# A two-layer graph kernel: output groups written during the second layer, and the bias added by TensorE

## The diff under test

In layer two, 42 of the 49 groups are loaded, summed and stored within the loop over quads. Quad n shows a group if its turn (n // 4) has reached `SHOWS_FROM` of its place (n % 4). The last seven groups' x1 is loaded during the layer into buffers that are free by then, and stored after it. The bias enters `acc` between the layers by a product of a row of ones and the bias. A test counts, from the destinations, whether an edge of a quad falls in a group that is written before it; if so, or if the first layer needs more than one pass, layer two runs one pass more. The steps that move the windows stand at the start of a pass instead of its end. The semaphore of the gathered rows is split in two.

```diff
+SHOWS_FROM = (6, 20, 10, 20)
+SHOW_CUTS = tuple(sorted({*SHOWS_FROM, *CUTS}))
+def shows(s):
+    return s.live and s.least >= SHOWS_FROM[s.u]
 ...
+        last_x1 = [shown[:, r] for r in range(RING)]
+        last_x1 += [x_part[:, 2 * r:2 * r + 2].rearrange("p i t d -> p (i t d)") for r in range(2)]
+        last_x1 += [w0[:].rearrange("k p b o -> k (p b o)")]
+        SHOW_LOAD_LAG, SHOW_STORE_LAG = 6, 9
 ...
+            def show_loads(w):                                   # SyncE
+                if shows(w):
+                    if not w.fixed or w.turn > SHOWS_FROM[w.u]:
+                        sp.wait_ge(f_out[w.u], place_uses(w) * 16)
+                    sp.dma_start(dense[:, w.u], x1_dram[:, bass.ds(shown_before(w) * (NG * D), NG * D)]
+                                 ).then_inc(f_x1_in[w.u], 16)
+            def show_stores(w):
+                if shows(w):
+                    sp.wait_ge(f_sum, shown_before(w) + (1 + w.past * SHOWN))
+                    sp.dma_start(group_dram(out, shown_before(w)), tiles).then_inc(f_out[w.u], 16)
 ...
                     for j in range(NG // 2):                     # TensorE, between the layers
-                        mm = pe.matmul(loops(b)[:, j], hT_sb[:, b.u, j * P:j * P + P],
-                                       loopw[:].rearrange("k a o -> k (a o)"), start=True, stop=True)
+                        pe.matmul(loops(b)[:, j], hT_sb[:, b.u, j * P:j * P + P],
+                                  loopw[:].rearrange("k a o -> k (a o)"), start=True, stop=False)
+                        mm = pe.matmul(loops(b)[:, j], ones[:], bias[:].rearrange("k a o -> k (a o)"),
+                                       start=False, stop=True)
 ...
+                def show(w):                                     # VectorE, in layer two
+                    dve.wait_ge(L.added, w.count(each=T))
+                    dve.wait_ge(f_x1_in[w.u], (place_uses(w) + 1) * 16)
+                    dve.scalar_tensor_tensor(tiles, acc[:, bass.ds(shown_before(w) * (NG * D), NG * D)], 0.0, tiles,
+                                             ALU.max, ALU.add).then_inc(f_sum, 1)
 ...
                     if lm:
                         choose(picked, 1)
+                    if layer == 1 and shows(s.back(L.add_lag)):
+                        show(s.back(L.add_lag))
 ...
+            dve.wait_ge(reach_made, REACHES)                     # VectorE, at the start
+            done(dve.tensor_tensor(reach[:], span[0:1, 0], reach[:], ALU.subtract))
+            done(dve.tensor_reduce(widest[0:1], reach[:], AX.X, ALU.min))
+            done(dve.tensor_scalar(widest[0:1], widest[0:1], 0, None, ALU.is_lt))
+            done(dve.tensor_scalar(passes1[0:1], passes[0:1], 2, None, ALU.is_ge))
+            done(dve.tensor_tensor(passes1[0:1], passes1[0:1], widest[0:1], ALU.max))
+            done(dve.tensor_tensor(passes1[0:1], passes1[0:1], passes[0:1], ALU.add))
 ...
-            def last(s):                                         # VectorE, after layer two
-                    dve.tensor_tensor(part, part, bias[:].unsqueeze(1).broadcast_to([P, NG, D]),
-                                      ALU.add).then_inc(f_bias, 1)
 ...
-            pipeline(dve, GROUPS, 1, last)
+            for j, x1 in enumerate(last_x1):
+                columns = slice((SHOWN + j) * NG * D, (SHOWN + j + 1) * NG * D)
+                dve.scalar_tensor_tensor(x1, acc[:, columns], 0.0, x1, ALU.max, ALU.add).then_inc(l_sum, 1)
```

More of the change, by code:

```diff
@@ L74, in window, with shown_before @@
     return next(w for first, w in reversed(WINDOWS) if n >= first)
+def shows(s):
+    return s.live and s.least >= SHOWS_FROM[s.u]
+def shown_before(s):
+    if not isinstance(s.turn, int):
+        return sum((s.turn - f if s.least >= f else 0) + (u < s.u and s.least >= f) for u, f in enumerate(SHOWS_FROM))
+    return sum(max(0, s.turn - f + (u < s.u)) for u, f in enumerate(SHOWS_FROM))
 def pipeline(eng, total, lags, step, past=0, head=1, cuts=()):
@@ L168, in two_layer_rgcn @@
         loopw = sb("loopw", [P, 2, D])
-        bias = sb("bias", [P, D])
+        bias = sb("bias", [1, 2, D])
+        ones = sb("ones", [1, P])
+        reach = sb("reach", [1, ET], I32)
+        passes1 = sb("passes1", [P, 1], I32)
         idx = sb("idx", [P, RING, T], I32)
@@ L226, in __init__ @@
                 s.sel_in = [sem(f"sel_in{n}{i}") for i in range(RING)]
-                s.rows_in = [sem(f"rows_in{n}{i}") for i in range(RING)]
+                s.rows_in = [[sem(f"rows_in{n}{i}{h}") for h in range(2)] for i in range(RING)]
                 s.total_done = sem(f"total_done{n}")
@@ L277, in two_layer_rgcn @@
         f_x1_in = [sem(f"f_x1_in{i}") for i in range(RING)]
-        f_bias = sem("f_bias")
         f_sum = sem("f_sum")
         f_out = [sem(f"f_out{i}") for i in range(RING)]
+        l_x1_in = sem("l_x1_in")
+        l_sum = sem("l_sum")
+        l_out = sem("l_out")
+        reach_made = sem("reach_made")
         quads_by_window = [n for n, _ in WINDOWS] + [QUADS]
+        MOVES = 2 * len(WINDOWS)
         edge_tiles_by_window = [(T * n, T * quads_by_window[i + 1], w) for i, (n, w) in enumerate(WINDOWS)]
         acc_tiles = acc[:].rearrange("p (t d) -> p t d", d=D)
+        quads = [Step(n // RING, n % RING, QUADS) for n in range(QUADS)]
+        SHOWN = sum(shows(q) for q in quads)
+        shown_by_place = [sum(shows(q) for q in quads[u::RING]) for u in range(RING)]
+        assert GROUPS - SHOWN == len(last_x1)
+        lowest = [NG * shown_before(q) for q in quads]
+        REACHES = len(set(lowest))
         HT_LAG, ACC_LAG = 4, 6
+        SHOW_LOAD_LAG, SHOW_STORE_LAG = 6, 9
+        LAST_STORES = len(last_x1) + 1
         X_LAG = 4
@@ L294, in loops, with load_passes @@
             return ps_y[s.u % 2][:, 0:2].rearrange("n t b o -> n (t b o)").rearrange("n (j m) -> n j m", m=2 * D)
-        def load_passes(eng, kind):
-            return nc.values_load(passes[0:1, 0:1], engines=[kind], min_val=1, max_val=-(-NT // WINDOWS[0][1]),
+        def load_passes(eng, kind, layer):
+            count = passes1 if layer else passes
+            return nc.values_load(count[0:1, 0:1], engines=[kind], min_val=1, max_val=-(-NT // WINDOWS[0][1]) + layer,
                                   skip_runtime_bounds_check_because="a span of node tiles over WIN")
@@ L301, in high, with place_uses @@
             return words.bitcast(BF16).rearrange("... (d two) -> ... d two", two=2)[..., 1]
+        def place_uses(w):
+            return w.turn - SHOWS_FROM[w.u] + w.past * shown_by_place[w.u]
         def group_dram(table, n):
@@ L335, in x_load, with last_loads @@
                     sp.dma_start(x_part[0:NR, s.u, NF % T], x[NF * P:N, :]).then_inc(L.x_tail, 16)
+            def last_loads(s):
+                first = RING * SHOWS_FROM[0]
+                if s.fixed and s.n == first:
+                    for u in range(RING):
+                        sp.wait_ge(m_x1_out[u], 16 * ((GROUPS - u + RING - 1) // RING))
+                        sp.wait_ge(m_h_out[u], 16 * ((GROUPS - u + RING - 1) // RING))
+                    sp.wait_ge(m_acc, GROUPS)
+                if s.fixed and first <= s.n < first + len(last_x1):
+                    n = SHOWN + s.n - first
+                    sp.dma_start(last_x1[s.n - first], x1_dram[:, n * NG * D:(n + 1) * NG * D]).then_inc(l_x1_in, 16)
+            def show_loads(w):
+                if shows(w):
+                    if not w.fixed or w.turn > SHOWS_FROM[w.u]:
+                        sp.wait_ge(f_out[w.u], place_uses(w) * 16)
+                        sp.sem_inc(held["sp"], 1)
+                    sp.dma_start(dense[:, w.u], x1_dram[:, bass.ds(shown_before(w) * (NG * D), NG * D)]
[3 more added lines that the diff above has]
+                    sp.wait_ge(f_sum, shown_before(w) + (1 + w.past * SHOWN))
+                    sp.sem_inc(held["sp"], 1)
+                    tiles = dense[:, w.u].rearrange("p (t d) -> p t d", d=D)
+                    sp.dma_start(group_dram(out, shown_before(w)), tiles).then_inc(f_out[w.u], 16)
             def edge_loads(L, layer, index):
-                passes_r = load_passes(sp, mybir.EngineType.SP)
+                passes_r = load_passes(sp, mybir.EngineType.SP, layer)
                 def step(s):
@@ L342, in step @@
                         if s.had(RING):
-                            sp.wait_ge(L.rows_in[s.u], s.uses(16 * T, ago=1))
-                            sp.sem_inc(held["sp"], 1)
+                            for h in range(2):
+                                sp.wait_ge(L.rows_in[s.u][h], s.uses(8 * T, ago=1))
+                                sp.sem_inc(held["sp"], 1)
                         sp.dma_start(idx[:, s.u], index[:, bass.ds(s.n * T, T)]).then_inc(L.idx_in[s.u], 16)
@@ L356, in step @@
                                     .broadcast_to([D, T * P])).then_inc(L.mask_in[m.u], 16)
+                    if layer == 1:
+                        last_loads(s)
```

(91 more changed lines are left out.)

## What the kernel has to compute

```python
h = jnp.maximum(_layernorm(x, axis=-1), 0.0)
x = x + _L0_gnn_ref(h, L0_gnn_weight, src, dst, edge_type_16)      # sum over edges of h[src] @ W0[type]
h = jnp.maximum(_layernorm(x, axis=-1), 0.0)
x = x + _L1_gnn_ref(h, src, dst, edge_type_16, ...)                # relu(sum over edges + h_bias + h @ loop_weight)
# dst = (50000 * uniform ** 2), sorted
```

## Where the time went without the edit

| What | Value |
|---|---|
| time, median of 3 | 1368.86 us (1367.9 to 1369.48) |
| the profiled execution's own time; its span | 1368.62 us; 1366.8 us |
| TensorE matmuls busy | 1099.4 us (80%) |
| VectorE busy | 1191.0 us (87%) |
| ScalarE busy | 994.3 us (73%) |
| GpSimd busy | 822.6 us (60%) |
| `dense<-x_dram` (SyncE's queue), 256 KB, 49 times | 3.1 us from issue to landing |
| `out<-dense` (SyncE's queue), 256 KB, 48 times | 3.4 us from issue to landing |

### One profiled run, no edit

The page is one execution under the profiler, slowest core; times in us unless marked ns, Lnnn a source line. Parts: engine busy times, 40 slices in busy tenths (PEclk is TensorE's granted clock), DMA queues, the critical chain, the costliest instruction groups (busy, mean ns, idle before and its releaser), DMA issues.

```text
span 1366.8 us, 43318 instructions
## 1 busy us (share of the span) xinstructions
PE 1099.4 (80%) x11036; PEld 949.4 (69%) x11036; DVE 1191.0 (87%) x3252; ACT 994.3 (73%) x3140; POOL 822.6 (60%) x845
## 2 busy tenths in 40 slices
PE   0699999999999999956665999999999999997000
PEld 0577777787777787855554888888888888886000
DVE  7699999999999999999994788888888888888665
ACT  4888888888888887716774777777898999997000
POOL 5777777776666676404444777777777777770000
PEclk9999999999999999988998999999999999999555
DMA  4444444444444444305555333333333333330999
GB/s 95 93 101 97 97 101 95 100 96 91 93 91 93 91 95 91 73 9 200 215 215 159 82 81 80 78 77 80 79 79 78 81 80 77 78 75 26 245 247 235
DMA packets 272218, 145.22 MB, mean 106 GB/s; under 512 B 189361, under 2 KB 240689, under 8 KB 272148
## 3 DMA queue, kind: packets, MB, share of 16 engines
q1 hardware_dynamic: 244292, 118.02, 32.4%
q0 software_dynamic: 25088, 25.74, 12.0%
q10 hardware_dynamic: 2768, 0.62, 0.2%
HBM read 104.55 MB, written 38.89 MB: 105 GB/s over the span
## 4 chain that ended last, share of the span: by engine, by line
issue 27%; DVE 24%; POOL 20%; DMA 8%; PE 6%; ACT 6%; DVEq 5%; SPq 2%; POOLq 0%; ACTq 0%
POOL rows L451 18%; DMA out<-dense 6%; DVE msg L791 5%; PE ps_y L499 5%; DVE acc L840 4%; DVE masked L776 3%; DVE hot L812 3%; DVE spread L957 2%; ACT twice L624 2%; ACT scratch L606 2%; DVEq L856 1%; ACT scratch L591 1%; POOL dense L467 1%; PE ps_w L515 1%; DVE sums L938 1%
## 5 line engine op out<-in xcount | busy, mean ns | idle before, releaser
L499 PE MATMUL ps_y<-w,masked 128*128 128x256 f32 x3136 | 723.0, 384 | 24.6 <-DVE msg L791 22.8
L499 PEld LDWEIGHTS ps_y<-w,masked 128*128 128x128 f32 x3136 | 583.2, 191 | 118.7 <-DVE msg L791 44.0
L451 POOL DMA_INDIRECT rows<-in_x,idx x392 | 384.2, 980 | 171.8 <-issue 128.2
L451 POOL DMA_INDIRECT rows<-h_dram,idx x392 | 375.6, 958 | 129.0 <-issue 118.3
L840 DVE TENSOR_TENSOR acc<-ps_w,acc 128x128 f32 (+2 forms) x784 | 264.7, 338 | 36.9 <-PE ps_w L515 13.0
L791 DVE COPY_PREDICATED msg<-sel,ps_y 128x256 f32<-128x256 uint8 x588 | 257.8, 438 | 38.6 <-DVE msg L791 23.0
L776 DVE TENSOR_TENSOR masked<-ps_t,mask 128x512 f32<-128x512 f32 x392 | 267.6, 684 | 23.6 <-PE ps_t L488 21.4
L515 PE MATMUL ps_w<-msg,hot 128*128 128x64 bf16 x2176 | 213.3, 192 | 8.1 <-DVE acc L840 8.1
L624 ACT ACTIVATE twice<-rows,shift,rstd 128x128 f32<-128x128 f32 x392 | 161.5, 482 | 72.9 <-DVE shift L767 70.8
L515 PE MATMUL ps_w<-low,hot 128*128 128x64 bf16 x2176 | 213.1, 192 | 0.0
L515 PE MATMUL ps_w<-rest,hot 128*128 128x64 bf16 x2176 | 213.0, 193 | 0.0
(11 more groups left out here) (77 smaller groups left out, 1122.8 us busy)
## 6 DMA issues: line engine op xcount, KB each, us to landing
mask<-mask_dram SPq DMA_DIRECT2D x784, 64.0 KB
x_dram<-acc SPq DMA_DIRECT2D x49, 256.0 KB, 2.0
h_dram<-shown SPq DMA_DIRECT2D x49, 256.0 KB, 2.0
dense<-x_dram SPq DMA_DIRECT2D x49, 256.0 KB, 3.1
x_part<-in_x SPq DMA_DIRECT2D x97, 128.0 KB
out<-dense SPq DMA_DIRECT2D x48, 256.0 KB, 3.4
rows<-in_x,idx POOLq DMA_INDIRECT x392
rows<-h_dram,idx POOLq DMA_INDIRECT x392
```

Source lines behind the costliest of these rows:

```text
L451: nc.gpsimd.indirect_dma_start(out=rows[:, s.u, t], out_offset=None, in_=table, in_offset=bass.IndirectOffsetOnAxis(ap=idx[:, s.u, t:t + 1 ...
L499: mm = pe.matmul(ps_y[s.u % 2][:, t].rearrange("e b o -> e (b o)"), masked[:, s.u % 2, p, t * P:t * P + P], weights(p), start=(p == 0), st ...
```

## On the chip

New time over old: 1.0727, so slower.

The kernel became slower: 1468.44 us (median of 4, 1467.78 to 1468.87) against 1369.03 us before, a ratio of 1.0727 (95% interval 1.0708 to 1.0746). The prediction said 1305 us, and faster.

A forecast was written before the change was run, and what follows sets the result against it. The prediction took the kernel's end, from 1275 us on, to be bounded only by memory traffic. From 1368.9 us it took 92 off the end and added 15 (layer two), 9 (bias) and 4 (preparations): about 1305 us, range 1288 to 1326.

The forecast's parts named there:

- product and bias cost TensorE alike, so 36.4 us are added to 53.4 of 85 us: Between the layers: each bias product costs TensorE what a loop product does, so it would need 89.8 us for 35 groups.
- the 9 us taken from it: Between the layers: time the bias products would add over 49 groups, with waits between the engines, 9 us.
- Even with every sum (29 us) and every bias product (51 us over 49 groups) in full on the path it would stay under 1369: Whole kernel, worst case: all sums and bias products lengthen the run in full, yet it stays below 1369 us.
- 0.96 for faster: Whole kernel: chance 0.96 that the change makes it faster, against 0.01 for the same and 0.03 for slower.
- a second pass of layer two: Layer two: an edge of a later quad in a written group forces another pass, some 500 us, about 1800 us in all.
- The end: Stretch from 1275 us on: about 92 us leave it; seven stores, the first sum and the last store's latency leave 13 us.
- 15 were forecast: Layer two: growth of 15 us, from 7 us for late sums, 4 us for earlier sums and 4 us for added traffic.
- 29 us of sums: Layer two: 42 sums of 0.69 us moved into VectorE's stream, 29 us in all, expected to show only in part.
- Half of 18 sums of 0.69 us: Layer two, last 18 quads, each with a sum: about half of each sum's 0.69 us should show, 7 us.
- The preparations: Some twelve small added steps on VectorE, of 0.16 to 0.69 us each, adding 4 us.

## Review

### Why the prediction was wrong

**The main cause.** The kernel became slower because between the layers TensorE now alternates a loop product of 128 rows with a bias product of one row, eight changes in each of 49 groups. Each change stalls TensorE by about 0.30 us at half clock (a product every 0.72 us, where the kernel before took 0.425 us at that clock), and its granted clock stays at 0.50, 1.2 GHz, for the whole part, which grew from 115.6 to 318.3 us. With the bias contracted over 128 rows, as many products in the same order, the part took 118.3 us and the kernel 1282.0 us in place of 1468.4: the changes of rows alone cost 186 us, and without them the rest is 6.4% faster than before. With 64 rows it was 1469.0 us again. With the one-row products of each group in a row, two changes in place of eight, it was 1296.6 us.

**The step that failed** is "product and bias cost TensorE alike, so 36.4 us are added to 53.4 of 85 us", and the 9 us taken from it for the time that the bias would add between the layers; it added 202.7 us. By columns the step holds: over 128 rows, TensorE was busy for 84.2 of 85 us at clock 1.00 and the part grew by 2.7 us. But the price was read from a loop product among its like, and every product on the page of the kernel before contracts 128 rows; none showed what a product of other rows costs beside it. A group of eight node tiles took 6.5 us, and 2.5 us with the bias over 128 rows. Of the 4.0 us between them an estimated 8 x 0.30 = 2.4 us are stalls at half clock, and 8 x (0.425 - 0.22) = 1.6 us are the products themselves at half clock, where 0.22 us is a product's time at 1.00.

The Trainium skill has a rule that would fit, without a price: "Changing tiling mode (not just tile) drains the TensorE" (TensorEngine Tiling (Array Packing), Tiling Modes), where tiles of 64 and of 32 rows are modes beside the one of 128. The section does not say that an ordinary product of one or of 64 rows beside one of 128 is such a change. The runs show a stall for both, about 0.30 us a change at half clock, and not that it is this drain. The Trainium skill also says that a product of 32 rows takes the time of one of 128 (TensorE: Matmul & The Clock Gate, Why this matters for your kernels). No run here has 32 rows; one-row products that follow each other came near it (four in 1.09 us, beside 0.99 for four of 128 rows), and where the rows alternate a product took 0.72 us in place of 0.425.

**The clock.** It was at half when the part began, in every run: TensorE had thinned out and paused. The kernel before, at the end of layer one (window and length in us; busy us and count for TensorE, its weight loads, VectorE, ScalarE and GpSimd; granted clock, DMA share, GB/s):

```profile
600.00:605.00 5.00, 1.76 (x48) 1.52 (x48) 4.54 (x15) 0.00 (x0) 0.00 (x0) 1.00 0.00 0
605.00:610.00 5.00, 2.02 (x48) 1.74 (x48) 3.74 (x14) 0.00 (x0) 0.00 (x0) 0.69 0.00 2
610.00:615.00 5.00, 0.00 (x0) 0.00 (x0) 4.64 (x10) 1.59 (x4) 3.34 (x4) 0.50 0.14 52
...
625.00:630.00 5.00, 3.35 (x29) 2.97 (x27) 4.77 (x12) 3.68 (x9) 2.19 (x3) 1.00 0.57 214
```

There it was back at 1.00 from 625 us on, with TensorE busy for 63% of the 85 us after 630; in the changed kernel it stayed at 0.50 for over 300 us with TensorE counted as busy all the time, and rose after 945 us, when the last one-row product (936.4 us) was over. One-row products alone do not hold it: in a row they ran at 1.00. So the alternation held the clock down; that it did so through the stalls is the likely reading, but no run separates the two. With the one-row products in a row, a group with its two changes took 2.61 us at full clock, and its eight products 2.08 us against 1.78 without changes, an estimated 0.15 us a change. Six more changes would make the group 3.5 us and the part an estimated 172 us. So the half clock accounts for an estimated 146 of the 203 us.

**The bound that failed.** "Even with every sum (29 us) and every bias product (51 us over 49 groups) in full on the path it would stay under 1369" took for the bias the price of a known product, at full clock, as the worst case. 0.96 for faster rested on that bound. The way to a slower kernel that was named, a second pass of layer two, did not happen: the edge products of the two layers count 3136 records before and after.

**What was right.** The end went from 106.9 to 12.8 us, where 13 us were forecast. With the bias over 128 rows, layer two, with 42 sums in it and 117 GB/s in place of 79 from 740 to 1240 us, grew by 7 us (524.7 to 531.9), and with no bias product by 11 us (535.7), where 15 were forecast. So of the 29 us of sums less showed than was taken; which part is the sums, the traffic or the split semaphore of the gathered rows, no run separates. (Half of 18 sums of 0.69 us, which the forecast put at 7 us, is 6.2 us.) The preparations moved the first sum into `acc` from 62.2 to 65.0 us, 2.8 us for the forecast 4, but layer one ended no later.

### What to carry to other kernels

Price a new instruction from a row of its own shape in its own surroundings; where no row has that shape, the price is open, and a bound from its neighbours is no bound. A product with fewer rows (here 1 and 64), slipped between products of 128, can cost far more than its columns: fill it up to 128 rows (here 128 copies and 1/128), which took as long as no bias product at all (1282.0 and 1282.7 us), or put the small ones in a row (1296.6 us). An engine that is counted as busy all the time may still be stalled: read the spacing of its starts and the granted clock beside its busy time.

### What the hardware showed

Alternating products of 128 and of 1 or 64 rows started every 0.72 us at 1.2 GHz, against 0.425 us for products of 128 rows at that clock; one row and 64 rows differ by 0.6 us in 1468. At a change the weights began to load with the product, and not 0.22 us ahead of it. At 2.4 GHz a change cost an estimated 0.15 us (eight products with two changes in 2.08 us, against 1.78 without). The granted clock stayed at 0.50 through 300 us in which TensorE's records leave no gap, and was at 1.00 where the same products came in runs of four.
